# Layer 0's main attention: projecting the later head pairs during the units of the pair ahead

## The chip, the cores and the metric

One Trainium2 chip, all 8 of its cores. Each core computes one of the 8 rows of the batch by itself, 512 tokens of 128 features, and no core talks to another. The metric is the device time of the slowest core, in microseconds (us); lower is better.

## What is computed

The program is a four-layer network. The change touches one branch of layer 0: softmax attention with 16 heads of 64 features and rotary position, in bf16. Layer 0's other branch is a two-layer local attention with a gated MLP, in f32, on the same normalised input, and both are added to x:

```python
q = input_embeds @ Wq.T + bq          # k and v alike
q, k = _apply_rope(split_heads(q), split_heads(k))   # q*cos + rotate_half(q)*sin
scores = jnp.einsum('bhqd,bhkd->bhqk', q, k) * scale
attn = jax.nn.softmax(scores, axis=-1)
out = jnp.einsum('bhqk,bhkd->bhqd', attn, v)
return out.transpose(0, 2, 1, 3).reshape(B, S, 1024) @ Wo.T + bo
# layer 0:
x = x + _L0_attn_ref(xn, ...) + _L0_ffn_ref(xn, ...)
```

## The kernel before

Features lie on the 128 partitions, tokens along the free axis. Two heads fill 128 partitions, so the 16 heads are 8 pairs, numbered c. `rotate_half` is made by a second product with permuted weights (`wqp`, `wkp`), so q of a pair is two 128x512 products, rounded to bf16 by ScalarE, then biased, multiplied by cos and sin and added by VectorE. That is a rotation here: two TENSOR_SCALAR (L563), two TENSOR_TENSOR (L567) and one add (L571).

Main attention (class `Attention`) is a list of steps, the same list on every engine. Its first 20 steps project: 16 make q or k of a pair, 4 make v (biased at L577). Then come 64 units, one for each head and block of 128 queries. A unit's score matmul (L486) runs on PE; DVE takes the row maximum out of PSUM (L594) and subtracts it (L597); ACT takes the exponential (L517) and its sum (L527); DVE inverts two sums at once (L611); POOL scales the row (L541); SP transposes it by DMA; PE multiplies a head's four blocks with v (L475) eight steps behind the score. A pair's finished heads are copied out of PSUM by DVE (L584) and go through the output projection (`output`, L494), which accumulates over pairs in the PSUM bank `y_ps`. Score matmuls and projections share two PSUM banks `s_ps`.

Local attention (`LocalLayer`, twice) is a list of steps too: 8 projections with q/k normalisation (PE L721, L729, L735; DVE L938, L946, L954; POOL L841, L843), a stretch that spreads the norms of k and makes v (PE L748, L757), 16 group steps of windowed softmax (PE L773; DVE L979, L983, L987; ACT L897, L906; POOL L853), and a tail of output projection, layer norm and MLP.

What sets the order is `share`: it goes through the two lists by their `COSTS` tables and takes the next step of the lane that has used the smaller share of its own total. Each engine is given the same merge, fixed when the program is built; each engine runs its queue in order, and semaphores make it wait. So a matmul of one branch that waits holds the other branch's matmuls behind it.

```python
COSTS = [1.6] * NP + [1.55] * NU + [1.0] * OUT + [3.0]
lane = min(going, key=lambda g: (g[2] + 0.5 * g[1][0]) / g[3] if g[1] else 1.0)
```

Layer 0 falls into eight stages, four for each local layer, cut here where the local branch's work on the engine that waits begins: projections (stages 1 and 5), spreading and v (2 and 6), groups with the first part of the tail (3 and 7), the rest of the tail (4 and 8). Layers 1 to 3 follow behind a barrier.

Of the kernel before, what the change touches and what calls it, by code (L numbers as in the profile page):

```python
# [370 lines left out]
class Attention:  # L371
# [65 lines left out]
    def tensor(self, pe):  # L437
# [12 lines left out]
        for c in range(C0):  # L450
            for pair in (("wq", "wqp"), ("wk", "wkp")):
                for name in pair:
                    product(wb(name)[:, c * P:(c + 1) * P], xn[:, :])
                yield
# [42 lines left out]
    def scalar(self, act):  # L497

        for m in range(self.NP):
            for i in range(2):  # L500
# [2 lines left out]
                if n < 4 * C0:
                    if m >= 2 and i == 0:
                        act.wait_ge(self.qk_ready, m - 1)
                    dst = self.rot[m % 2][:, i, :]
# [38 lines left out]
    def vector(self, dve):  # L545
# [9 lines left out]
        for m in range(self.NP + 1):  # L555
            n = m - 1
            if 0 <= n < 2 * C0:
                c, which = divmod(n, 2)
                r = rot[n % 2]
                dve.wait_ge(self.proj_copied, 2 * n + 2)  # L560
                for i in range(2):
                    col = (2 * which + i) * C0 + c
                    ins = dve.tensor_scalar(r[:, i, :], r[:, i, :], bias[:, col:col + 1], 1.0 if which else D0 ** -0.5,  # L563
                                            ALU.add, ALU.mult)
                done(ins)
                for i in range(2):
                    ins = dve.tensor_tensor(r[:, i, :], r[:, i, :], wb("sin" if i else "cos"), ALU.mult)  # L567
                ins.then_inc(self.rotated, 1)
                dve.wait_ge(self.rotated, n + 1)
                dst = (self.kk if which else self.q)[:, c, :]  # L570
                dve.tensor_tensor(dst, r[:, 0, :], r[:, 1, :], ALU.add).then_inc(self.qk_ready, 1)  # L571
            elif n >= 2 * C0:
                t = n - 2 * C0
# [2033 lines left out]
```

## Time and profile before

| what | us |
|---|---|
| three runs: median, lowest, highest | 696.63, 694.81, 711.41 |
| the profiled execution, slowest core | 695.35 |
| its span, first to last instruction, core 1 | 693.6 |
| layer 0's last DVE instruction ends | 285.21 |

The profile is of one execution on the slowest core. Starts are us from the span's start. Busy shares say how full an engine was in a stretch; who waited for whom is read from the timelines, where a bracket gives the idle time before an instruction and what ended it. L numbers are lines of the kernel.

### The profile page before, as it was taken

To read this page: it belongs to the slowest core of one execution; us is meant where nothing else is said; L and a number is where in the kernel's file an instruction comes from. 1 tells how busy PE (TensorE), PEld (TensorE's weight loads), DVE (VectorE), ACT (ScalarE), POOL (GpSimd) and SP (SyncE) were. 2 spreads that over 40 slices of the span, in tenths; PEclk is the share of its full clock that TensorE was granted. 3 is DMA by queue.
4 is the path that set the end of the run, shared out by engine and by line. 5 is a ranking of instruction groups with operands and counts; after the bars stand their busy time and mean duration, and the time that the engine had idled before them with its cause. 6 is when DMAs were issued, how large, how long until landed. Compare 5 with 4: busy or idle time off the path is not lost. (4 is left out here: it accounts for less than half of the span.)

```text
span 693.6 us, 6827 instructions; the slowest of 8 cores (690.5 to 693.6 us)
## 1 busy us (share of the span) xinstructions
PE 565.2 (81%) x1761; PEld 262.5 (38%) x1761; DVE 509.3 (73%) x994; ACT 341.4 (49%) x712; POOL 280.9 (41%) x266
## 2 busy tenths in 40 slices
PE   3878787879889887789999979993888387788776
PEld 2444343424444433444445443342452133233322
DVE  3898796667767884458795634959539879999995
ACT  0436688564577994132222125541425966745530
POOL 0472244425934453000000001410001489998995
PEclk9998697789985999769999997995859579988988
DMA  8940002221231222311121000000120224342220
GB/s 237 357 159 0 1 17 46 54 46 32 39 68 33 39 61 62 106 64 45 55 83 46 0 1 0 0 1 1 34 87 3 61 61 121 62 124 58 61 62 15
DMA packets 43270, 41.64 MB, mean 60 GB/s; under 512 B 35776, under 2 KB 36032, under 8 KB 42592
## 3 DMA queue, kind: packets, MB, share of 16 engines
q1 hardware_dynamic: 43232, 41.21, 22.2%
q8 instruction: 15, 0.25, 0.1%
q14 instruction: 23, 0.19, 0.1%
HBM read 32.48 MB, written 0.33 MB: 47 GB/s over the span
## 5 line engine op out<-in xcount | busy, mean ns | idle before, releaser
L2149 DVE TENSOR_TENSOR_SCAN s_ss_st<-s_ss_da,s_banks 128x512 f32<-128x512 f32 x64 | 74.6, 1207 | 1.1
L541 POOL TENSOR_SCALAR s_exps<-s_exps,s_inv 128x512 bf16<-128x512 bf16 x64 | 45.1, 712 | 59.5 <-DVE s_inv L611 59.5
L853 POOL TENSOR_TENSOR s_loc_work<-s_loc_work,s_loc_tot 128x384 f32<-128x384 f32 x32 | 27.9, 872 | 51.5 <-DVE s_loc_tot L987 51.5
L594 DVE TENSOR_SCALAR_CACHE_REDUCE s_scores<-s_att_s 128x512 bf16<-128x512 f32 x64 | 43.5, 680 | 5.6 <-PE s_att_s L486 5.5
L268 POOL TENSOR_TENSOR s_sc_n_rstd<-s_sc_n_var,held_pack 128x4 f32<-128x4 f32 x3 | 3.0, 1007 | 101.7 <-DVE s_sc_n_var L262 101.7
L2286 PE MATMUL s_banks<-s_hid,s_experts 128*128 128x512 f32 x64 | 34.0, 657 | 11.9 <-DVE s_norm_cen L2348 11.9
L2185 POOL TENSOR_TENSOR s_ss_hc<-s_ss_st,s_ss_cs 128x512 f32<-128x512 f32 x32 | 40.8, 1274 | 6.7 <-DVE s_ss_st L2149 6.7
L517 ACT ACTIVATE s_exps<-s_scores 128x512 bf16<-128x512 bf16 x64 | 39.9, 623 | 6.7 <-DVE s_scores L597 6.4
L1387 DVE TENSOR_TENSOR s_hid<-s_gate,s_u_ps 128x512 f32<-128x512 f32 x32 | 22.0, 686 | 24.7 <-PE s_u_ps L1306 21.7
L527 ACT ACTIVATE s_junk_act<-s_exps 128x512 bf16<-128x512 bf16 x64 | 39.6, 619 | 0.1
L2190 POOL TENSOR_TENSOR s_ss_hc<-s_ss_st,s_ss_cs 128x512 f32<-128x512 f32 x31 | 39.5, 1274 | 0.0
L1999 PE MATMUL s_banks<-s_ss_hc,held_pack 128*128 128x512 f32 x64 | 35.1, 633 | 2.3 <-POOL s_ss_hc L2190 1.5
L1333 ACT ACTIVATE s_gate<-s_g_ps 128x512 f32<-128x512 f32 x32 | 18.4, 595 | 37.2 <-PE s_g_ps L1274 33.6
L1274 PE MATMUL s_g_ps<-xn,s_experts 128*128 128x512 f32 x64 | 35.9, 648 | 0.0
L2278 PE MATMUL s_banks<-xn,s_experts 128*128 128x512 f32 x64 | 34.3, 672 | 1.8 <-ACT s_hid L2315 1.8
L2315 ACT ACTIVATE s_hid<-s_banks,held_pack 128x512 f32<-128x512 f32 x32 | 21.9, 687 | 28.2 <-PE s_banks L2278 28.2
L1306 PE MATMUL s_u_ps<-s_weighted_x,s_experts 128*128 128x512 f32 x64 | 33.8, 610 | 0.8 <-DVE s_weighted_x L1380 0.8
L843 POOL TENSOR_TENSOR s_loc_rn<-s_loc_ss,held_pack 128x8 f32<-128x8 f32 x16 | 27.6, 1725 | 11.9 <-DVE s_loc_ss L938 11.9
L486 PE MATMUL s_att_s<-s_att_k,s_att_q 64*128 64x512 bf16 x64 | 25.9, 420 | 7.8 <-DVE s_scores L594 4.5
L509 ACT ACTIVATE s_rot<-s_att_s 128x512 bf16<-128x512 f32 x32 | 17.3, 595 | 28.5 <-PE s_att_s L447 26.5
L773 PE MATMUL s_loc_bank<-s_loc_k,s_loc_q 64*128 64x192 f32 x128 | 24.9, 434 | 6.9 <-DVE s_loc_work L979 6.2
L979 DVE SCALAR_TENSOR_TENSOR s_loc_work<-s_loc_bank,s_loc_rn,held_pack_early 128x192 f32<-128x192 f32 x64 | 23.4, 406 | 8.6 <-PE s_loc_bank L773 8.4
(456 smaller groups left out, 1387.7 us busy)
## 6 DMA issues: line engine op xcount, KB each, us to landing
s_ss_cs<-held_c SPq DMA_DIRECT2D x32, 256.0 KB, 3.7
s_experts<-in_moe SPq DMA_DIRECT2D x8, 768.0 KB, 4.3
held_pack<-in_pack SPq DMA_DIRECT2D x1, 4947.5 KB, 40.5
s_experts<-in_moe SPq DMA_DIRECT2D x8, 512.0 KB, 5.7
held_pack_early<-in_pack_early SPq DMA_DIRECT2D x1, 3050.0 KB, 26.2
held_pack_early<-in_pack_early SPq DMA_DIRECT2D x1, 1357.0 KB, 9.3
held_packb<-in_packb SPq DMA_DIRECT2D x1, 1320.2 KB, 14.4
held_pack_early<-in_pack_early SPq DMA_DIRECT2D x1, 1024.0 KB, 17.2
```

The costliest lines, as they stand in the source:

```text
L517: act.activation(self.ex[:, u % self.EXPS, :], self.sc[:, u % self.SCORES, :], ACT.Exp).then_inc(self.e_ready, 1)
L527: act.activation(self.junk_act[:, :], self.ex[:, u % self.EXPS, :], ACT.Copy, accum_out=self.stat(self.tot, u)).then_inc(self.summed_act, 1)
L541: pool.tensor_scalar(row, row, self.stat(self.inv, u), 1.0, ALU.mult, ALU.mult).then_inc(self.scaled, 1)
L594: dve.tensor_scalar(row, self.s_ps[u % 2][:, :], 1.0, MASKED, ALU.mult, ALU.max, accum_out=top).then_inc(self.s_copied, 1)
L1274: pe.matmul(self.g_ps[m % 2][:, :], self.ring[:, e % self.SLOTS, n * P:(n + 1) * P], self.k.xn[:, :], start=True, stop=True).then_inc(self ...
L1306: pe.matmul(self.u_ps[m % 2][:, :], self.ring[:, e % S, DFF + n * P:DFF + (n + 1) * P], self.xs[:, e, :], start=True, stop=True).then_inc( ...
L1999: pe.matmul(y, w("ident"), self.hc[:, j % self.HCS, 1, :], start=False, stop=(n == N_STATE - 1)).then_inc(self.ysum, 1)
L2149: dve.tensor_tensor_scan(self.st[:, r, c, way], self.da[:, u % self.DEEP, c, way], self.dbu[:, c, way], 0.0, ALU.mult, ALU.add).then_inc(s ...
L2185: pool.tensor_tensor(self.hc[:, h, 0, :], self.st[:, r, 0, :], row, ALU.mult).then_inc(self.hc0_out, 1)
L2190: pool.tensor_tensor(self.hc[:, h, 1, :], self.st[:, r, 1, :], row, ALU.mult).then_inc(self.hc1_out, 1)
L2278: pe.matmul(self.h_ps[m % 2], self.ring[:, e % S, n * P:(n + 1) * P], k.xn[:, :], start=True, stop=True).then_inc(self.h_in, 1)
L2286: ins = pe.matmul(self.y_ps, self.ring[:, e % S, DFF + c * P:DFF + (c + 1) * P], self.hid[:, e % self.PAIR, c, :], start=(c == 0), stop=(c ...
```

## The change

Only pair 0's q and k, and v, are projected ahead of the units now: `NP` falls from 20 steps to 6. The q and k of pair c are made during the 8 units of pair c-1. In unit r of those 8 PE makes one of the four products behind its score matmul (r = 0, 2, 3, 5, table `LATE`), into `y_ps`; ACT rounds it at r = 1, 3, 4, 6 (`COPIED`); DVE rotates q at r = 4 and k at r = 7 (`ROTATED`). The four products use one bank, so each but a pair's first waits for the copy of the one before. As `y_ps` is taken until pair 7 is projected, `output` of pairs 0 to 5 moves to unit steps 56 to 61. The rounding and rotating code is otherwise the same, moved into helpers. `COSTS` changes with it, and so the merge.

```diff
-    NP = 4 * C0 // 2 + NT
+    NP = 2 + NT
+    PAIR = 2 * NT
+    LATE = {0: 0, 2: 1, 3: 2, 5: 3}
+    COPIED = {1: 0, 3: 1, 4: 2, 6: 3}
+    ROTATED = {4: 0, 7: 1}
-    COSTS = [1.6] * NP + [1.55] * NU + [1.0] * OUT + [3.0]
+    COSTS = [1.2] * NP + [1.9] * NU + [1.0] * OUT + [3.0]
...
+    FIRST = 4 + 2 * NT
+    def late(self, c, m):
+        return self.FIRST + 4 * (c - 1) + m
...
-            u = i - self.OUT
-            if u >= 0 and u % (2 * NT) == 2 * NT - 1:
-                self.output(pe, u // (2 * NT))
+            for c in range(C0):
+                if i == max(self.PAIR * (c + 1) - 1 + self.OUT, self.PAIR * (C0 - 1) + c):
+                    self.output(pe, c)
...
+                c, r = i // self.PAIR + 1, i % self.PAIR
+                if c < C0 and r in self.LATE:
+                    m = self.LATE[r]
+                    if c > 1 or m:
+                        pe.wait_ge(self.proj_copied, self.late(c, m))
+                    pe.matmul(self.y_ps[:, :], wb(("wq", "wqp", "wk", "wkp")[m])[:, c * P:(c + 1) * P], xn[:, :],
+                              start=True, stop=True).then_inc(self.proj_ready, 1)
...
     def output(self, pe, c):
+        if c == 0:
+            pe.wait_ge(self.proj_copied, self.late(C0 - 1, 3) + 1)
...
+            c, r = i // self.PAIR + 1, i % self.PAIR
+            if c < C0 and r in self.COPIED:
+                m = self.COPIED[r]
+                act.wait_ge(self.proj_ready, self.late(c, m) + 1)
+                if m % 2 == 0:
+                    act.wait_ge(self.qk_ready, 2 * (c - 1) + m // 2 + 1)
+                self.rounded(act, self.y_ps, m)
...
+            c, r = i // self.PAIR + 1, i % self.PAIR
+            if c < C0 and r in self.ROTATED:
+                self.rotate(dve, c, self.ROTATED[r])
...
-                if u == 0:
-                    dve.wait_ge(self.qk_ready, 2 * C0)
```

What moves, at two places. DVE where the first local layer's projections begin, before (`rot0` and `rot1` are the two halves' buffers of main attention, `loc_work` is the local branch):

```order
L563 TENSOR_SCALAR s1_rot0<-s1_rot0,s1_bias32 128x512 x2
L567 TENSOR_TENSOR s1_rot0<-s1_rot0,held_packb 128x512 x2
L571 TENSOR_TENSOR s1_att_q<-s1_rot0 128x512
L946 SCALAR_TENSOR_TENSOR s1_loc_work<-s1_loc_bank2,held_pack_early 128x512
L954 SCALAR_TENSOR_TENSOR s1_loc_work<-s1_loc_bank0,held_pack_early 128x512
L563 TENSOR_SCALAR s1_rot1<-s1_rot1,s1_bias32 128x512 x2
L567 TENSOR_TENSOR s1_rot1<-s1_rot1,held_packb 128x512 x2
L571 TENSOR_TENSOR s1_att_k<-s1_rot1 128x512
L938 TENSOR_SCALAR s1_loc0_ss<-s1_loc_bank3 128x8
L946 SCALAR_TENSOR_TENSOR s1_loc_work<-s1_loc_bank2,held_pack_early 128x512
```

and now, with line numbers shifted by the new code (L644, L649, L653 are the rotation, L593 adds v's bias, L980, L988 and L972 are the local L946, L954 and L938):

```order
L644 TENSOR_SCALAR s1_rot0<-s1_rot0,s1_bias32 128x512 x2
L649 TENSOR_TENSOR s1_rot0<-s1_rot0,held_packb 128x512 x2
L653 TENSOR_TENSOR s1_att_q<-s1_rot0 128x512
L644 TENSOR_SCALAR s1_rot1<-s1_rot1,s1_bias32 128x512 x2
L649 TENSOR_TENSOR s1_rot1<-s1_rot1,held_packb 128x512 x2
L653 TENSOR_TENSOR s1_att_k<-s1_rot1 128x512
L980 SCALAR_TENSOR_TENSOR s1_loc_work<-s1_loc_bank2,held_pack_early 128x512
L988 SCALAR_TENSOR_TENSOR s1_loc_work<-s1_loc_bank0,held_pack_early 128x512
L593 TENSOR_TENSOR s1_att_v<-s1_att_v,held_packb 128x1024
L972 TENSOR_SCALAR s1_loc0_ss<-s1_loc_bank3 128x8
L980 SCALAR_TENSOR_TENSOR s1_loc_work<-s1_loc_bank2,held_pack_early 128x512
```

Pair 0's second rotation stands ahead of the local work, and the third is gone from this place; v's bias stands there. PE later in the same projections, before (L447 is a projection of main attention; L721, L729, L735 are local):

```order
L721 MATMUL s1_loc_bank1<-h,held_pack_early 128x512
L729 MATMUL s1_loc_bank3<-held_pack_early,s1_loc_work 128x2 x4
L735 MATMUL s1_loc_bank2<-h,held_pack_early 128x512
L447 MATMUL s1_att_s0<-xnb,held_packb 128x512
L447 MATMUL s1_att_s1<-xnb,held_packb 128x512
L721 MATMUL s1_loc_bank0<-h,held_pack_early 128x512
L729 MATMUL s1_loc_bank3<-held_pack_early,s1_loc_work 128x2 x4
L735 MATMUL s1_loc_bank2<-h,held_pack_early 128x512
```

and now (L755, L763, L769 are the local three, L497 a score matmul, L504 a late product):

```order
L497 MATMUL s1_att_s1<-s1_att_k,s1_att_q 128x512
L755 MATMUL s1_loc_bank0<-h,held_pack_early 128x512
L763 MATMUL s1_loc_bank3<-held_pack_early,s1_loc_work 128x2 x4
L769 MATMUL s1_loc_bank2<-h,held_pack_early 128x512
L497 MATMUL s1_att_s0<-s1_att_k,s1_att_q 128x512
L504 MATMUL s1_att_y<-xnb,held_packb 128x512
L755 MATMUL s1_loc_bank1<-h,held_pack_early 128x512
L763 MATMUL s1_loc_bank3<-held_pack_early,s1_loc_work 128x2 x4
L769 MATMUL s1_loc_bank2<-h,held_pack_early 128x512
```

Two projections a step have become a score matmul, or a score matmul and one late product.

## Rows read from the trace of the kernel before

**Rows 1.** Busy time by engine in eight stages of layer 0: us and instructions (x); PEclk, DMA.
```profile
core 1: us, PE busy (x) PEld busy (x) DVE busy (x) ACT busy (x) POOL busy (x), PEclk, DMA share, GB/s
22.08:55.33 33.25, 24.28 (x110) 13.05 (x108) 32.70 (x66) 12.98 (x25) 21.52 (x16) 0.99 0.63 218
55.33:70.35 15.02, 13.69 (x56) 8.02 (x56) 12.90 (x37) 11.37 (x22) 1.61 (x1) 0.80 0.00 1
70.35:127.47 57.12, 47.02 (x218) 21.94 (x219) 41.40 (x125) 44.04 (x132) 23.29 (x28) 0.76 0.14 29
127.47:160.75 33.28, 27.25 (x69) 11.06 (x70) 22.41 (x66) 20.06 (x43) 9.18 (x13) 0.79 0.21 44
160.75:189.92 29.17, 26.67 (x116) 13.86 (x115) 23.36 (x56) 15.23 (x37) 26.02 (x23) 1.00 0.15 28
189.92:205.39 15.47, 13.18 (x55) 7.11 (x55) 9.74 (x30) 10.82 (x25) 6.99 (x9) 0.87 0.33 67
205.39:261.00 55.61, 48.66 (x234) 23.10 (x234) 43.98 (x138) 46.76 (x144) 27.94 (x37) 0.82 0.25 48
261.00:285.21 24.21, 17.37 (x54) 7.71 (x53) 13.77 (x31) 8.09 (x17) 4.95 (x8) 0.93 0.19 39
```

**Rows 2.** DVE's timeline in stage 1: start, duration, instruction.
```profile
35.84 0.61 DVE L563 TENSOR_SCALAR s_rot<-s_rot,s_bias 128x512 bf16<-128x512 bf16 x2
36.48 1.71 DVE L567 TENSOR_TENSOR s_rot<-s_rot,held_packb 128x512 bf16<-128x512 bf16 x2
...
38.64 0.74 DVE L946 SCALAR_TENSOR_TENSOR s_loc_work<-s_loc_bank,held_pack_early 128x512 f32<-128x512 f32 x1
...
39.95 0.60 DVE L563 TENSOR_SCALAR s_rot<-s_rot,s_bias 128x512 bf16<-128x512 bf16 x2
```

**Rows 3.** PE's timeline in the same stretch; in brackets the idle time before it.
```profile
38.87 1.02 PE L729 MATMUL s_loc_bank<-held_pack_early,s_loc_work 128*128 128x2 f32 x8 [0.84 <-DVE s_loc_ss L938]
```

**Rows 4.** POOL's timeline in stage 5.
```profile
178.04 1.26 POOL L841 TENSOR_TENSOR s_loc_k<-s_loc_work 128x512 f32<-128x512 f32 x1
179.27 1.66 POOL L843 TENSOR_TENSOR s_loc_rn<-s_loc_ss,held_pack 128x8 f32<-128x8 f32 x1
```

**Rows 5.** PE's timeline: the first matmul of stage 2 and of stage 6.
```profile
55.33 2.04 PE L757 MATMUL s_loc_bank<-held_pack_early,h 128*128 128x512 f32 x2 [1.29 <-DVE s_loc_ss L938]
...
189.92 1.13 PE L757 MATMUL s_loc_bank<-held_pack_early,h 128*128 128x512 f32 x2 [2.40 <-POOL s_loc_k L841]
```

**Rows 6.** Costliest groups of layer 0: busy us, mean ns of one; idle before.
```profile
L594 DVE TENSOR_SCALAR_CACHE_REDUCE s_scores<-s_att_s 128x512 bf16<-128x512 f32 x64 | 43.5, 680 | 5.6 <-PE s_att_s L486 5.5
...
L527 ACT ACTIVATE s_junk_act<-s_exps 128x512 bf16<-128x512 bf16 x64 | 39.6, 619 | 0.1
...
L597 DVE TENSOR_SCALAR s_scores<-s_scores,s_top 128x512 bf16<-128x512 bf16 x64 | 26.2, 409 | 2.3
...
L509 ACT ACTIVATE s_rot<-s_att_s 128x512 bf16<-128x512 f32 x32 | 17.3, 595 | 28.5 <-PE s_att_s L447 26.5 <-DVE s_att_q L571 1.6 <-DVE s_att_k L571 0.3
...
L577 DVE TENSOR_TENSOR s_att_v<-s_att_v,held_packb 128x1024 bf16<-128x1024 bf16 x4 | 2.7, 671 | 0.0
```

**Rows 7.** DVE's timeline in stage 2: two rotations with POOL idle, their first instruction.
```profile
55.10 0.60 DVE L563 TENSOR_SCALAR s_rot<-s_rot,s_bias 128x512 bf16<-128x512 bf16 x2
...
56.88 0.61 DVE L563 TENSOR_SCALAR s_rot<-s_rot,s_bias 128x512 bf16<-128x512 bf16 x2
```

**Rows 8.** Busy time, columns as in rows 1, in a stretch of group steps of stage 3.
```profile
86.94:108.20 21.26, 16.93 (x116) 8.99 (x116) 19.39 (x59) 19.47 (x64) 10.25 (x14) 1.00 0.08 17
```

**Rows 9.** The whole timeline around 94 us: a score matmul and the next exponential.
```profile
94.18 0.39 PE L486 MATMUL s_att_s<-s_att_k,s_att_q 64*128 64x512 bf16 x1
...
94.78 0.62 ACT L517 ACTIVATE s_exps<-s_scores 128x512 bf16<-128x512 bf16 x1
```

**Rows 10.** DMA issues: KB of one and us from issue to landing.
```profile
held_packb<-in_packb SPq DMA_DIRECT2D x1, 768.0 KB, 18.5
```

**Rows 11.** SP's queue: the issue of that load.
```profile
3.05 1.19 SPq L2442 DMA_DIRECT2D held_packb<-in_packb  x1
```

More of the change, by code:

```diff
@@ L448, in product @@
             n += 1
[L450 to L454, printed above, removed]
+        for pair in (("wq", "wqp"), ("wk", "wkp")):
+            for name in pair:
+                product(wb(name)[:, 0:P], xn[:, :])
+            yield
         self.k.need(pe, "att_v")
@@ L482, in tensor @@
                 if i == 0:
-                    pe.wait_ge(self.proj_copied, n)
+                    pe.wait_ge(self.proj_copied, self.FIRST)
                 if i >= 2:
@@ L502, in scalar @@
                 act.wait_ge(self.proj_ready, n + 1)
[L503 to L506, printed above, removed]
-                else:
-                    dst = self.v[:, (n - 4 * C0) // 2, i * T:(i + 1) * T]
-                act.activation(dst, self.s_ps[n % 2][:, :], ACT.Copy).then_inc(self.proj_copied, 1)
+                if n < 4:
+                    self.rounded(act, self.s_ps[n % 2], n)
+                else:
+                    act.activation(self.v[:, (n - 4) // 2, i * T:(i + 1) * T], self.s_ps[n % 2][:, :],
+                                   ACT.Copy).then_inc(self.proj_copied, 1)
             yield
         for i in range(self.STEPS):
+            c, r = i // self.PAIR + 1, i % self.PAIR
[5 more added lines that the diff above has]
+                self.rounded(act, self.y_ps, m)
             u = i - self.EXP
@@ L530, in scalar, with rounded @@
         yield
+    def rounded(self, act, bank, m):
+        act.activation(self.rot[m // 2][:, m % 2, :], bank[:, :], ACT.Copy).then_inc(self.proj_copied, 1)
     def gpsimd(self, pool):
@@ L548, in vector @@
         done = Chain(dve, self.dve_done)
-        bias, rot = self.bias, self.rot
+        bias = self.bias
         k.need(dve, "att_qk")
@@ L556, in vector @@
             n = m - 1
[L557 to L573, printed above, removed]
+            if 0 <= n < 2:
+                self.rotate(dve, 0, n)
+            elif n >= 2:
+                t = n - 2
                 if t == 0:
@@ L619, in vector, with rotate @@
         yield
+    def rotate(self, dve, c, which):
+        wb, r = self.k.w, self.rot[which]
+        dve.wait_ge(self.proj_copied, 2 * which + 2 if c == 0 else self.late(c, 2 * which + 1) + 1)
+        for i in range(2):
+            col = (2 * which + i) * C0 + c
+            ins = dve.tensor_scalar(r[:, i, :], r[:, i, :], self.bias[:, col:col + 1], 1.0 if which else D0 ** -0.5,
+                                    ALU.add, ALU.mult)
+        ins.then_inc(self.rotated, 1)
+        dve.wait_ge(self.rotated, 4 * c + 2 * which + 1)
+        for i in range(2):
+            ins = dve.tensor_tensor(r[:, i, :], r[:, i, :], wb("sin" if i else "cos"), ALU.mult)
+        ins.then_inc(self.rotated, 1)
+        dve.wait_ge(self.rotated, 4 * c + 2 * which + 2)
+        dst = (self.kk if which else self.q)[:, c, :]
+        dve.tensor_tensor(dst, r[:, 0, :], r[:, 1, :], ALU.add).then_inc(self.qk_ready, 1)
 def shift_tokens(eng, dst, src):
```

## The prediction

> **What bounds the kernel now.** I first cut layer 0 into its eight stages and asked for each engine's busy time in each, then read the timelines of the engines that are full. Layer 0 ends at 285.21 of the 693.6 us span; the 408.4 us behind it are the same instructions, so the change is worth what it does to the first 285. In [rows 1] the reader is to see that no engine is full everywhere, and that the full one changes. In stage 1 (first local projections) DVE is busy 32.70 of 33.25 us while ACT has 12.98. In stage 5, the second local layer's projections, DVE has slack (23.36 of 29.17) and PE (26.67) and POOL (26.02) are full, though ten units of main attention lie in it. In stages 3 and 7 ACT and DVE are the fullest, and in the best-packed stretch of stage 3 both are over 90% [rows 8]. The rest of stages 3, 4, 7 and 8 is a chain of the local tail with gaps on every engine.
>
> Stage 1 is full because every local projection stands next to one rotation. One period is 39.95 - 35.84 = 4.11 us [rows 2]: the rotation takes 2.8 of it (35.84 to 38.64), the local work 1.3. PE's timeline in the same stretch waits 0.84 us a period for DVE [rows 3].
>
> **The change part by part.** By the order of the two programs 16 rotations stay 16 and 64 units stay 64; only places change. Before, 15 rotations lay up to the end of stage 2 and one in stage 3. Now two stand ahead of stage 1, one each in stages 1 and 2, six in stages 3 and 4, two in stage 5, one in stage 6 and three in stage 7. Units go from 0 to 9 in stages 1 and 2, and fall from 27 to 25 in stages 3 and 4, 10 to 9 in stage 5, 5 to 3 in stage 6, 20 to 16 in stage 7; stage 8 keeps 2.
>
> Stage 1. Seven periods lose the rotation. What is late next is PE: 4.11 - 0.84 = 3.27 us of its own work a period [rows 2, 3], which keeps its size, as two projections become a score or a v product and a late one (second pair of order pieces). POOL's work is less, 1.26 + 1.66 = 2.92 us [rows 4]; its scalings of units stand behind all of it. Gain 7 x 0.84 = 5.9 us. Pair 0's second rotation now stands ahead of the first local product: a rotation with POOL idle takes 56.88 - 55.10 = 1.78 us [rows 7], a loss of 1.8. At the end PE's first matmul of stage 2 waited 1.29 us for DVE's L938, which stood behind a rotation [rows 5]; now it should wait for POOL instead, as in stage 6, and I take the 1.3 as gained. Sum -5.4 us. Bounds: with stage 5's measured length, 29.17 for 33.25, the gain is 4.1 - 1.8 = 2.3; with POOL's 2.92 as the period it is 7 x 1.19 - 1.8 + 1.3 = 7.8.
>
> v's products come some 50 us earlier and need their weights. That load is issued at 3.05 us and lands 18.5 us later [rows 10, 11], at 21.6; the first v product stands behind the local products whose result DVE takes up at 22.08 at the earliest [rows 1]. I cost it at nothing; a wait there could be a few tenths of a us.
>
> Stage 2 becomes like stage 6, which holds five units: 15.02 against 15.47 us. It gets four; I take +0.4.
>
> Stages 3 and 4, 90.4 us together. On DVE a unit costs 0.68 + 0.41 = 1.09 us and v's bias 0.67 [rows 6]. A rotation costs between 1.78 [rows 7] and 2.8 [rows 2]; I take the middle, 2.3, since POOL works through under half of these stages [rows 1]. DVE gets -2 x 1.09 + 5 x 2.3 - 4 x 0.67 = +6.6 us. It was busy 63.8 of 90.4 us. Where it was the bound (21.26 us, 91% [rows 8]) a quarter of that lands on the path, 1.6; the rest lies in the gaps of the chain. Two units fewer stand in the tail's queues, so I take +1.0. Bounds: -2 (the units leave the path and the rotations cost nothing) and +6.6 (all on the path).
>
> Stage 5: DVE +2 x 2.3 - 1.1 = 3.5, to 26.9 of 29.2 us; PE and POOL get slightly less. I take 0, bounds -1 and +3.5. Stage 6: two units less, one rotation more, -0.3, bounds -1 and +1.
>
> Stage 7: DVE -4 x 1.09 + 3 x 2.3 = +2.5 on 43.98 of 55.61 us; ACT, the fullest (46.76), gives back four units' exponential and sum and takes four copies of 0.60 [rows 6]. I take -0.5, bounds -3 and +2.5. Output projections of pairs 0 to 5 gather here and in the last tail; they read finished heads, and each is one matmul of the kind of a score, 0.39 us [rows 9]; five more are 2 us on PE's 48.66, in gaps. Stage 8: 0.
>
> Sum: -5.4 + 0.4 + 1.0 + 0 - 0.3 - 0.5 = -4.8 us, so 695.35 becomes 690.6 in the profiled execution. The runs' median, 696.63, is 1.3 above that execution; half way between them the forecast is 691 us. Two per cent of 696.63 is 13.9 us, about what a measurement of this kernel can tell from no change.
>
> **A rule weighed against the trace.** In rows 2 two multiplications of a rotation take 1.71 us, and a rotation 2.8, while POOL works; with POOL idle a rotation takes 1.78 [rows 7]. The Trainium skill, page "SBUF — State Buffer", section "Who interferes with whom", says that VectorE and GpSimd share a pair of ports: a VectorE instruction with two SBUF inputs, or in a two-port mode, and a GpSimd instruction that reads SBUF exclude each other, and the later one waits to the end. The rows agree. By that rule alone every rotation that meets POOL's work would cost the upper price, which is the second rival.
>
> **The rivals.**
> First, the gain is kept and more comes. Stage 7's groups get fewer units (16 in place of 20), ACT is as full as DVE there [rows 8], and a unit takes ACT an exponential and a sum of 0.62 us each [rows 6, 9]. Then stage 7 gives 3 us, stages 3 and 4 give 2, stage 1 its upper 7.8: about 683 to 681, say 682. Against it: DVE's load rises in just these stages.
>
> Second, no change. Ten or more rotations go where POOL is active and cost 2.8; stage 5 has POOL busy 26.02 of 29.17 us, stage 3 23.29 of 57.12 [rows 1]. DVE then gets +9.1 in stages 3 and 4 and +4.5 in stage 5; with 2.5 and 2 of it on the path and 1 in stage 7, the sum is -5.4 + 0.4 + 5.5 - 0.3 = +0.2, so 696. For it: DVE is over 90% in the packed groups. By the port rule this is what happens everywhere.
>
> Third, slower: PE's queue held by the single bank. A late product waits for ACT's copy of the one before, and PE runs nothing else meanwhile, the local matmuls included. The second-to-third product is the tightest: PE is to issue it in the same unit in which ACT copies. In the groups PE's score ended at 94.57, and ACT's next attention instruction started at 94.78 [rows 9]; a copy of 0.60 put there ends at 95.38, 0.8 us after PE is ready. There are 7 pairs x 3 such waits = 21. If 14 of them cost 0.8 on the path it is +11.2, and the sum is +6.4: 702. It decides from 4.8 / 21 = 0.23 us a wait. Against it: in the projections ACT has half its time free and copies before PE comes by, and elsewhere PE has gaps that the wait can use.
>
> That the change does not do what it says can be left out: the order shows the later rotations inside the units.
>
> **How the numbers follow.** Forecast 691, own range 686 to 694: 0.50. First rival, 682: 0.17. Second, 696: 0.20. Third, 702: 0.13. Of each outer rival about half is left out, 0.08 below 681 and as much above 703 with the forecast's own tail; the bounds of the parts alone would reach from about 681 to beyond 703 if they all fell on one side. Faster by over 2% means below 682.7: most of the first rival, 0.15. Slower by over 2% means above 710.6: 0.03, the third rival with nearly all its waits on the path. Same 0.82.
>
> **What would show it.** Right: stage 1's period near 3.3 us with PE waiting for nothing of DVE's, stage 2's first spreading matmul some 5 us earlier and released by POOL, DVE over 90% in the group steps, stages 5 to 8 within 2 us of their old lengths. Stage 1 wrong: a period of 3.6 or more. The third rival: PE idle ahead of the late products with ACT's rounding as releaser, over 5 us in total. The second: rotations in stages 3 and 5 at 2.8 us and those stages longer by 2 us or more each. The forecast as a whole is wrong if layer 0 ends before 272 or behind 291 us.

## The result, and the profile after

The changed kernel took 711.43 us (median of 10 runs, 709.33 to 715.03), the kernel before 696.23 us in the same series: a ratio of 1.022, with a 95% interval of 1.019 to 1.025. Measured once more beside three experiments it was 1.0225 (1.0203 to 1.0246). It is slower by about 15 us, where 691 had been forecast. Executions in which the cores of one die stood at a lower clock than the others are left out of all comparisons here, and so are the four cores of run c1 that did.

Busy time by engine in the eight stages of layer 0 of the changed kernel, on its slowest core (span 710.1 us); the lines answer to [rows 1].

```profile
core 2: us, PE busy (x) PEld busy (x) DVE busy (x) ACT busy (x) POOL busy (x), PEclk, DMA share, GB/s
23.83:51.57 27.74, 22.49 (x98) 12.29 (x97) 23.20 (x48) 13.09 (x24) 21.79 (x16) 0.92 0.69 235
51.57:67.59 16.02, 13.45 (x51) 7.05 (x51) 9.73 (x28) 10.54 (x24) 5.68 (x7) 0.82 0.16 33
67.59:133.53 65.94, 54.98 (x232) 25.55 (x232) 48.88 (x143) 46.73 (x140) 25.20 (x32) 0.74 0.19 37
133.53:167.55 34.02, 24.98 (x66) 10.25 (x66) 22.04 (x65) 18.51 (x39) 7.76 (x11) 0.80 0.17 36
167.55:197.18 29.63, 27.19 (x113) 13.89 (x111) 27.29 (x62) 15.41 (x35) 24.88 (x21) 0.95 0.12 19
197.18:211.57 14.39, 13.65 (x58) 6.89 (x58) 8.87 (x27) 10.81 (x26) 5.74 (x8) 0.87 0.29 59
211.57:274.25 62.68, 52.38 (x231) 24.16 (x230) 46.31 (x139) 44.65 (x136) 25.43 (x34) 0.75 0.17 34
274.25:298.46 24.21, 17.37 (x54) 7.75 (x53) 13.78 (x31) 8.10 (x17) 4.55 (x7) 0.93 0.18 38
```

Read against [rows 1], stage by stage: the first local step starts 1.75 us later; stage 1 is 5.5 us shorter; stage 2 is 1.0 longer, stage 3 8.8, stage 4 0.7, stage 5 0.5; stage 6 is 1.1 shorter; stage 7 is 7.1 longer; stage 8 is the same. That is +13.25 at the end of layer 0, and the instructions behind it, unchanged, take 411.6 us for 408.4. So the gain of stage 1 came, and the two group stages, 3 and 7, took back three times as much; layer 0 ends at 298.46 us, past the 291 that was to tell the forecast wrong. In stage 7 no engine's work explains this: DVE has 2.33 us more, ACT 2.11 less, PE 3.72 more, part of it at a lower clock (0.75 for 0.82), and the stage is 7.1 longer. DVE's busy share of the stage fell from 79% to 74%; over 90% in the group steps was to be a sign that the forecast held.

What happens there shows at the head of stage 7: DVE's timeline, and below it the next group's instruction on PE, ACT and POOL (start, duration, idle time before it and its releaser in brackets).

```profile
212.23 0.55 DVE L1017 TENSOR_REDUCE s_loc_nm<-s_loc_work 128x2 f32<-128x384 f32 x1
212.70 0.61 DVE L644 TENSOR_SCALAR s_rot<-s_rot,s_bias 128x512 bf16<-128x512 bf16 x2
213.34 0.76 DVE L649 TENSOR_TENSOR s_rot<-s_rot,held_packb 128x512 bf16<-128x512 bf16 x2
214.13 0.42 DVE L653 TENSOR_TENSOR s_att_k<-s_rot 128x512 bf16<-128x512 bf16 x1
214.48 0.68 DVE L611 TENSOR_SCALAR_CACHE_REDUCE s_scores<-s_att_s 128x512 bf16<-128x512 f32 x1
...
215.21 0.35 DVE L614 TENSOR_SCALAR s_scores<-s_scores,s_top 128x512 bf16<-128x512 bf16 x1
215.47 0.74 DVE L1013 SCALAR_TENSOR_TENSOR s_loc_work<-s_loc_bank,s_loc_rn,held_pack_early 128x192 f32<-128x192 f32 x2
```

```profile
212.25 0.60 PE L807 MATMUL s_loc_bank<-s_loc_k,s_loc_q 64*128 64x192 f32 x4 [0.21 <-DVE s_loc_work L1013]
216.27 1.01 PE L807 MATMUL s_loc_bank<-s_loc_k,s_loc_q 64*128 64x192 f32 x4 [3.42 <-DVE s_loc_work L1013]
...
216.83 0.45 ACT L931 ACTIVATE s_loc_work<-s_loc_work,s_loc_nm 128x192 f32<-128x192 f32 x1 [3.03 <-DVE s_loc_nm L1017]
...
216.96 0.83 POOL L887 TENSOR_TENSOR s_loc_work<-s_loc_work,s_loc_tot 128x384 f32<-128x384 f32 x1 [4.12 <-DVE s_loc_tot L1021]
```

PE has the next group's scores ready at 212.85 (212.25 + 0.60). DVE takes them up at 215.47, because a rotation (212.70 to 214.55) and the unit behind it stand ahead of L1013 in DVE's queue. Meanwhile PE idles 3.42 us, ACT 3.03 and POOL 4.12: each waits for DVE, and none runs anything else. The Trainium skill, page "TensorE: Matmul & The Clock Gate", section "Architectural detail: the array is 16× 32×32, not 1× 128×128", says that ScalarE's and VectorE's queues are strict FIFO; the trace agrees, as L1013, ready for 2.6 us, passes nothing. The same four score matmuls take 0.60 us ahead of the gap and 1.01 behind it: the granted clock stood at 1.00 (2.4 GHz) ahead of it and at 0.50 (1.2 GHz) behind it (columns as in [rows 1]).

```profile
211.57:212.90 1.33, 1.07 (x6) 0.39 (x5) 1.30 (x5) 0.89 (x4) 1.27 (x2) 1.00 0.24 51
216.27:217.28 1.01, 1.00 (x4) 0.50 (x4) 0.60 (x2) 0.45 (x2) 0.33 (x1) 0.50 0.00 0
```

The waits of PE in stage 7, first of the kernel before, then of the changed one (total us, times, longest us):

```profile
PE s_loc_bank L773 <- DVE s_loc_work L979: 2.7, 4, 1.7
```
```profile
PE s_loc_bank L807 <- DVE s_loc_work L1013: 7.6, 5, 3.4
```

And over all of layer 0, the late products, their roundings and the rotations by line (busy us, mean ns of one, idle before):

```profile
L559 ACT ACTIVATE s_rot<-s_att_y 128x512 bf16<-128x512 f32 x28 | 16.5, 588 | 1.8 <-PE s_att_y L504 1.8
L504 PE MATMUL s_att_y<-xnb,held_packb 128*128 128x512 bf16 x28 | 12.7, 452 | 0.9 <-ACT s_rot L559 0.9
L649 DVE TENSOR_TENSOR s_rot<-s_rot,held_packb 128x512 bf16<-128x512 bf16 x28 | 13.6, 525 | 0.5
L644 DVE TENSOR_SCALAR s_rot<-s_rot,s_bias 128x512 bf16<-128x512 bf16 x28 | 12.4, 486 | 0.0
```

PE waited 0.9 us in all for a rounding ahead of a late product: the single bank, the forecast's way to a slower kernel, is not what happened.

### The profile page after: what moved, and what is told of

The parts are those of the page before. It is cut to its first block and busy times, and to the rows that moved or that the text cites. A ratio compares the mean times of both kernels' runs of the same rounds, so it can differ in the third digit from the quotient of the medians.

```text
span 710.1 us, 6826 instructions; the slowest of 8 cores (696.8 to 710.1 us)
## 1 busy us (share of the span) xinstructions
PE 578.0 (81%) x1761; PEld 266.6 (38%) x1761; DVE 509.8 (72%) x994; ACT 341.4 (48%) x712; POOL 280.3 (39%) x266
## 5 line engine op out<-in xcount | busy, mean ns | idle before, releaser
L1421 DVE TENSOR_TENSOR s_hid<-s_gate,s_u_ps 128x512 f32<-128x512 f32 x32 | 22.0, 686 | 24.7 <-PE s_u_ps L1340 21.6
L497 PE MATMUL s_att_s<-s_att_k,s_att_q 64*128 64x512 bf16 x64 | 28.3, 443 | 13.0 <-DVE s_scores L611 9.8
L807 PE MATMUL s_loc_bank<-s_loc_k,s_loc_q 64*128 64x192 f32 x128 | 27.2, 480 | 10.8 <-DVE s_loc_work L1013 9.7
L2312 PE MATMUL s_banks<-xn,s_experts 128*128 128x512 f32 x64 | 34.4, 673 | 1.8 <-ACT s_hid L2349 1.8
L1340 PE MATMUL s_u_ps<-s_weighted_x,s_experts 128*128 128x512 f32 x64 | 33.9, 611 | 0.8 <-DVE s_weighted_x L1414 0.8
L1013 DVE SCALAR_TENSOR_TENSOR s_loc_work<-s_loc_bank,s_loc_rn,held_pack_early 128x192 f32<-128x192 f32 x64 | 23.5, 409 | 13.8 <-PE s_loc_bank L807 13.6
L931 ACT ACTIVATE s_loc_work<-s_loc_work,s_loc_nm 128x192 f32<-128x192 f32 x64 | 28.3, 446 | 7.7 <-DVE s_loc_nm L1017 7.7
L832 PE MATMUL s_loc_bank<-held_pack,s_loc_work 128*128 128x128 f32 x112 | 26.7, 374 | 4.5 <-POOL s_loc_work L887 4.5
## 6 DMA issues: line engine op xcount, KB each, us to landing
held_pack_early<-in_pack_early SPq DMA_DIRECT2D x1, 3050.0 KB, 26.2
held_packb<-in_packb SPq DMA_DIRECT2D x1, 1320.2 KB, 14.2
```

What stands on the lines that cost most here:

```text
L1340: pe.matmul(self.u_ps[m % 2][:, :], self.ring[:, e % S, DFF + n * P:DFF + (n + 1) * P], self.xs[:, e, :], start=True, stop=True).then_inc( ...
L2312: pe.matmul(self.h_ps[m % 2], self.ring[:, e % S, n * P:(n + 1) * P], k.xn[:, :], start=True, stop=True).then_inc(self.h_in, 1)
```

## The experiments

The theories: 1, a rotation among the groups lengthens the chain of the local groups because it stands ahead of it in DVE's queue; 2, the late products and their roundings hold PE and ACT; 3, the new places of units, v products and outputs cost by themselves. The table holds the lengths of the stages (cut as in [rows 1]) and of what lies behind layer 0, in us, as medians over the eight cores of the profiled execution, that execution's time, and the ratio to the kernel before with its 95% interval, where there is one. From core to core stages 4 and 6 of the kernel before have two pairs of lengths, 30.9 with 16.6 and 33.3 with 15.5; differences of 2 us in stage 4 are read with that in mind.

| kernel | us | ratio | 1 | 2 | 3 | 4 | 5 | 6 | 7 | 8 | behind |
|---|---|---|---|---|---|---|---|---|---|---|---|
| before | 695.35 | 1 | 33.2 | 14.4 | 56.6 | 30.9 | 30.0 | 16.6 | 55.6 | 24.2 | 408.3 |
| changed | 711.87 | 1.022 (1.019–1.025) | 27.7 | 15.6 | 64.0 | 33.9 | 29.6 | 14.4 | 62.7 | 24.2 | 411.7 |
| a1 short rotations | 692.83 | 0.996 (0.993–0.999) | 25.8 | 14.4 | 58.0 | 32.5 | 29.3 | 15.6 | 57.7 | 24.0 | 409.5 |
| a2 no products, roundings | 705.56 | 1.010 (1.007–1.013) | 27.7 | 14.9 | 61.9 | 33.7 | 29.6 | 14.2 | 59.6 | 24.2 | 411.5 |
| a3 no late work | 674.90 | 0.968 (0.962–0.973) | 26.7 | 13.4 | 52.4 | 29.9 | 27.8 | 13.3 | 52.4 | 24.3 | 406.9 |
| a4 outputs at the end | 696.98 | 1.000 (0.998–1.003) | 33.2 | 14.4 | 56.7 | 33.9 | 30.0 | 16.6 | 55.8 | 24.2 | 408.3 |
| b2 changed, bias in rounding | 711.32 | 1.015 (1.000–1.030) | 28.2 | 15.3 | 60.5 | 31.7 | 29.2 | 15.5 | 59.4 | 25.0 | 408.3 |
| b3 before, bias in rounding | 689.89 | 0.995 (0.978–1.012) | 28.1 | 13.0 | 56.0 | 33.3 | 29.2 | 15.5 | 55.6 | 24.2 | 408.7 |
| d1 before, bias on ACT | 703.16 | none | 30.1 | 18.6 | 56.5 | 32.1 | 29.9 | 16.5 | 55.6 | 24.2 | 409.7 |
| d2 six rotations more | 707.75 | 1.018 (1.015–1.021) | 33.3 | 14.3 | 56.4 | 30.9 | 37.3 | 16.2 | 64.9 | 24.3 | 406.3 |
| d3 rotations in pieces | 704.35 | 1.013 (1.010–1.017) | 26.2 | 14.5 | 62.7 | 31.9 | 30.0 | 16.4 | 61.4 | 25.0 | 408.6 |
| d4 changed, again | 713.01 | 1.022 (1.020–1.025) | 27.7 | 15.3 | 65.0 | 34.0 | 29.6 | 14.4 | 62.7 | 24.2 | 411.6 |
| e1 no roundings | 707.02 | none | 27.7 | 15.1 | 63.2 | 33.7 | 30.0 | 14.0 | 62.6 | 24.2 | 406.6 |
| e2 one product | 706.60 | 1.015 (1.007–1.022) | 27.7 | 15.9 | 63.0 | 34.4 | 30.5 | 15.2 | 59.4 | 24.7 | 408.9 |
| e3 part of the bias on ACT | 695.37 | 0.996 (0.993–0.999) | 29.6 | 13.7 | 56.2 | 33.3 | 29.5 | 16.0 | 55.7 | 24.2 | 409.9 |
| e4 the same six in pieces | 708.04 | 1.015 (1.011–1.019) | 33.3 | 14.5 | 56.9 | 33.3 | 33.2 | 16.1 | 60.5 | 24.2 | 409.4 |

**a1 to a4: one part at a time.** a1 leaves out four of five instructions of the late rotations:

```diff
     def rotate(self, dve, c, which):
...
+        if c:
+            dve.tensor_tensor((self.kk if which else self.q)[:, c, :], r[:, 0, :], r[:, 1, :],
+                              ALU.add).then_inc(self.qk_ready, 1)
+            return
```

> The changed kernel with the 14 rotations of pairs 1 to 7 cut to their last addition: four of five DVE instructions are left out, the waits, products, copies and places stay. Theory 1, the rotations lengthen the chain of the local groups because they stand ahead of it in DVE's queue: stages 3 and 7 fall by about 6 us each, back to 57 and 56, and the time to about 698. Theory 2, PE held by the late products' single bank and ACT by the copies: these stay as they are, stages 3 and 7 stay within 2 us of 63, time about 708. Theory 3, the new places of units and outputs cost by themselves: the same as theory 2, about 708.

a2 empties the tables of late products and roundings:

```diff
-    LATE = {0: 0, 2: 1, 3: 2, 5: 3}
-    COPIED = {1: 0, 3: 1, 4: 2, 6: 3}
+    LATE = {}
+    COPIED = {}
```

> The changed kernel without the 28 late products on PE and their 28 roundings on ACT; the 14 late rotations stay at full length and turn what lies in their tile. Theory 1 (rotations in DVE's queue): stages 3 and 7 stay within 2 us of 63, time about 708. Theory 2 (single bank, copies): stages 3 and 7 fall by 5 us or more each, time about 699. Theory 3 (places alone): no change beyond 2 us, 709.

a3 empties ROTATED too; POOL fills q and k of pairs 1 to 7 at the start.

> The changed kernel without late products, roundings and rotations; pairs 1 to 7 use q and k filled with zeros at the start. Only the new places of units, v products and outputs are left of the change. Theory 1: as with the rotations cut, stages 3 and 7 at 56 to 57, time about 697. Theory 2: the same, about 697, but then most of the gain shows already without products. Theory 3 (places alone): stages 3 and 7 stay above 60, time above 703.

a4 is the kernel before with the changed kernel's condition for the outputs:

```diff
-            u = i - self.OUT
-            if u >= 0 and u % (2 * NT) == 2 * NT - 1:
-                self.output(pe, u // (2 * NT))
+            for c in range(C0):
+                if i == max(2 * NT * (c + 1) - 1 + self.OUT, 2 * NT * (C0 - 1) + c):
+                    self.output(pe, c)
```

> The kernel before with one part of the change alone: the output projections of pairs 0 to 5 wait for the last units. Theories 1 and 2: within 1.5 us of before, 695 to 698. Theory 3, if the outputs are what costs in stage 7: stage 7 longer by 3 us or more, time 700 or more.

Shortening the rotations took 18 us off (711.43 to 693.56, medians), by the table 12.4 of it in stages 3, 4 and 7; leaving out products and roundings took 6.6 (to 704.86), between what theories 1 and 2 expected. Theory 3 falls: the new places alone (a3) make stages 3 and 7 shorter than before, 52.4 each, and the outputs at the end cost nothing (a4). That a3 reaches 675 and not 697 was expected by nobody: of its q and k being zeros, and of its higher clock (0.87 in both group stages), a part may come. The rows of stages 3, 4 and 7, first of a2 (rotations, no products), then of a3:

```profile
67.20:130.40 63.20, 50.80 (x224) 24.13 (x224) 49.12 (x143) 42.91 (x132) 24.59 (x32) 0.76 0.18 38
130.40:164.19 33.79, 24.64 (x61) 10.60 (x61) 22.04 (x64) 16.82 (x35) 7.75 (x11) 0.75 0.17 36
...
208.02:267.94 59.92, 48.30 (x228) 23.44 (x226) 46.10 (x139) 42.70 (x132) 25.37 (x34) 0.80 0.18 36
```
```profile
65.18:117.57 52.39, 43.26 (x224) 21.14 (x224) 39.98 (x124) 42.56 (x132) 24.71 (x32) 0.87 0.24 41
117.57:147.46 29.89, 23.86 (x61) 10.38 (x61) 18.47 (x54) 16.58 (x35) 7.53 (x11) 0.78 0.27 49
...
188.59:240.93 52.34, 44.18 (x228) 21.33 (x226) 39.83 (x123) 42.46 (x132) 25.37 (x34) 0.87 0.20 40
```

From the table, stage 7 then adds up as 55.6 - 3.2 (four units fewer) + 7.2 (three rotations) + 3.1 (products and roundings) = 62.7, and stages 3 and 4 as 87.5 - 5.2 (two units, one rotation and v's biases fewer) + 13.3 (six rotations) + 2.3 = 97.9. The terms are differences of runs whose granted clocks differ too (stage 7: 0.82, 0.87, 0.80, 0.75), so each holds some of the clock's effect. A rotation costs 2.4 us of time in stage 7 and 2.2 in stages 3 and 4; in DVE's instructions it is 2 x 0.486 + 2 x 0.525 + 0.46 = 2.5 us. Nearly all of it lands on the path.

**d2, e4: the price by itself.** d2 adds six rotations on a tile that nobody reads any more to the kernel before, three in stage 5 and three among the groups of stage 7; e4 adds the same instructions one by one over the units.

```diff
+    EXTRA = (29, 32, 35, 43, 49, 52)
...
         for i in range(self.STEPS):
+            if i in self.EXTRA:
+                r = rot[0]
...
```

> The kernel before with six rotations more, on a tile that nobody reads any more: three with units in stage 5 and three with units among the groups of stage 7. Nothing else is changed, no late products, no other places. If a rotation among the groups costs its whole length there, stage 7 goes from 55.6 to 62 or 63 us (2.2 to 2.4 each), and stage 5, where DVE has slack, from 29.2 or 30.0 by less than 1 us each, to 32 at most. If the prediction's quarter were right, stage 7 would stay below 57.5.

> The kernel before with the work of six rotations more on DVE, cut into single instructions: fifteen over the nine units of stage 5, fifteen over the first twelve units of stage 7. As whole rotations they cost stage 7 9.2 us (55.6 to 64.8) and stage 5 3.0 or 7.3. If the sum of DVE's work counts, stage 7 is again at 63 or more. If the block's length counts, stage 7 is below 60 and stage 5 gets less than 3.

Stages 5 and 7 of d2, then stage 7 of e4:

```profile
160.21:192.44 32.23, 27.57 (x114) 13.82 (x115) 29.61 (x69) 13.83 (x34) 26.40 (x23) 0.97 0.13 28
...
208.55:273.35 64.80, 51.68 (x232) 24.12 (x234) 51.61 (x153) 47.29 (x144) 28.84 (x38) 0.76 0.22 44
```
```profile
208.98:269.44 60.46, 50.28 (x234) 22.65 (x234) 50.98 (x152) 47.29 (x144) 29.46 (x38) 0.83 0.24 47
```

Three whole rotations gave DVE 51.61 - 43.98 = 7.6 us more in stage 7 [rows 1] and made it 9.2 longer: 3.1 each, more than their own length, where the forecast's quarter would have kept the stage below 57.5. In pieces, 7.0 us more of DVE made it 4.9 longer, between what the sum alone and the block alone were expected to give. So both count: about 0.7 us of time for each us of DVE work as such, and about half a us more for each us that stands in a block. With the blocks the granted clock was 0.76 (0.79 on five cores, which took 64.9), with the pieces 0.83, beside 0.82 before: the price of the pieces is not one of a lower clock. In stage 5, where DVE had 5.8 us to spare, three rotations cost 3.0 us on three cores (clock 0.97) and 7.3 on five (0.82): more than expected.

**d3, d4 (and b1, the same kernel as d3): the changed kernel with its rotations in pieces.** d3 replaces the table of rotations:

```diff
-    ROTATED = {4: 0, 7: 1}
+    PIECES = {2: ((0, 0),), 4: ((0, 1),), 5: ((0, 2), (1, 0)), 7: ((1, 1), (1, 2))}
```

> The changed kernel with each late rotation cut into pieces: bias and multiplication of a half in the unit after its rounding, the addition one unit later for q, so blocks of 0.4 to 1.8 us in four units of eight in place of two blocks of 2.3. The DVE work is the same. Theory 1a (every us that a rotation takes on DVE in the groups lands on the chain, wherever it stands): time within 3 us of the changed kernel's 711, stages 3 and 7 near 63. Theory 1b (it is the long unbroken block ahead of a local group that costs, and short ones would fit into the gaps): stages 3 and 7 fall by 3 us or more each, time 704 or less.

> The changed kernel with each late rotation cut into pieces, once more beside the changed kernel on one chip. The DVE work is the same. If the length of an unbroken block matters, stage 1 is near 26.2, stage 7 is 3 us or more shorter than the changed kernel's at the same clock, and the time 5 us or more below the changed kernel's. If only the sum of DVE's work matters, both are within 3 us.

> The changed kernel itself, beside its cut form on the same chip: 711 us, stage 3 at 63 to 66, stage 7 at 62.7 on most cores and 59.9 on a core with the higher clock there.

Beside the changed kernel on one chip it was 1.013 for 1.022, medians 5.6 us apart; by the table 1.5 less in stage 1, 4.4 in stages 3 and 4, 1.3 in stage 7 and 3.0 behind layer 0, and 2.0 more in stage 6. By these medians neither expectation holds as it stands. But the cores stood at different clocks: at 0.86 stage 7 took 57.0 us on two cores of d3 and 59.9 on the one core of d4 that had it, 2.9 less. As in e4, block and sum share the price. In its first run (b1) the profiled execution took 708.60 us, ratio 1.013 (1.005–1.021).

**e1, e2: product or rounding?** e1 leaves out the roundings, e2 all late products but one.

> The changed kernel without the 28 late roundings on ACT; the late products stay on PE, the rotations turn what lies in their tile. Without both it was 705.3, 6.1 less than the changed kernel. If ACT's roundings are what costs: 705 to 706, stage 7 near 60. If PE's products are: 710 to 712, stage 7 near 62.7. If both share it: 708.

> The changed kernel without 27 of the 28 late products on PE; ACT rounds the same bank each time, the rotations stay. If ACT's roundings are what costs: 710 to 712, stage 7 near 62.7. If PE's products are: 705 to 706, stage 7 near 60. If both share it: 708.

Not told apart. Layer 0 ended at 294.2 us in e1, 294.6 in e2, 289.5 in a2 with neither, and 295.0 in the changed kernel (medians over cores). Each alone gives 1 us or less there, both 5.5, and what e1 and e2 gain beyond that lies behind layer 0. In stage 7 alone e1 stayed at 62.6 and e2 fell to 59.4, which points at the products; but the changed kernel itself took 59.9 there on core 5, at a clock of 0.86 (e2: 0.80 to 0.83), so that is not shown either.

**c1: what lies behind layer 0.** A pause on DVE ahead of layer 0's last addition, in the kernel before:

```diff
+                pause = Chain(dve, paused)
+                for _ in range(24):
+                    pause(dve.memset(att.junk[:, :], 0.0))
                 dve.tensor_tensor(k.x[:, :], k.x[:, :], u.y[:, :], ALU.add).then_inc(added, 1)
```

> The kernel before with a pause: 24 fills of an unused tile one after another on DVE ahead of layer 0's last addition, about 6 to 10 us, nothing else. What lies behind that addition is the same, 408.3 us long before and 411.7 on most cores of the changed kernel. If the 3.3 us of the changed kernel behind layer 0 come from where the TensorE clock stands when layer 0 ends, the length behind the addition moves here too, by 1 us or more on most cores. If not, it stays at 408.3 within 0.3 us.

The pause took 9.28 us. What lies behind it took 409.1, 409.1, 409.1 and 408.9 us on the four cores that are compared (2, 3, 6 and 7), where it had been 408.3 or 408.4 on all: a pause alone moves it, by 0.6 to 0.8 us, less than the 1 us that was expected if the clock's standing counts and more than the 0.3 if not. The changed kernel's own cores show more: with the same instructions seven of them took 411.6 or 411.7 us behind layer 0, and core 5 took 403.1. The 20 us that begin 230 us behind layer 0's end, in the kernel before, on core 2 and on core 5 of the changed one (columns as in [rows 1]):

```profile
515.21:535.21 20.00, 17.61 (x39) 5.26 (x37) 14.82 (x23) 11.76 (x22) 3.14 (x4) 0.91 0.01 2
```
```profile
528.46:548.46 20.00, 18.04 (x34) 6.04 (x32) 10.62 (x17) 11.48 (x21) 2.90 (x4) 0.74 0.00 0
```
```profile
523.69:543.69 20.00, 17.41 (x41) 5.18 (x39) 18.39 (x31) 12.07 (x22) 3.15 (x4) 1.00 0.06 12
```

With a granted clock of 0.91 there the part behind layer 0 is 408.4 us, with 0.74 411.6, with 1.00 403.1. This stretch alone does not set it: six other cores of the kernel before had 0.82 or 0.83 there, and 408.3 to 408.4 us.

**b2, b3, d1, e3: less work in a rotation.** If DVE's rotations cost, take work out of them. b2 and b3 put bias and scale into ACT's rounding, which leaves out the rounding between product and bias; d1 and e3 do them in a second ACT instruction, with all roundings kept. e3, by itself in stage 1:

```diff
+                if 1 <= m < self.SHARED:
+                    col = (2 * which + i) * C0 + c
+                    act.wait_ge(self.proj_copied, n + 1)
...
+                    act.activation(dst, dst, ACT.Identity,
+                                   bias=(self.bias if which else self.scaled_bias)[:, col:col + 1],
+                                   scale=1.0 if which else D0 ** -0.5).then_inc(self.biased, 1)
```

> The changed kernel with the bias and the scale of q and k put into ACT's rounding of the product: each rotation loses two of its five DVE instructions (0.61 to 1.17 us of about 2.3), ACT keeps its number of instructions. Theory 1: cutting four of five gave 17.9 us, so 1.28 for each late rotation; two of five are about 0.9 of the 1.9 us that were cut, so 14 x 0.6 = 8.5 us, time about 703, stages 3 and 7 near 60. A rival, that only the multiplications cost because they meet POOL's work: stays within 2 us of 711.

> The kernel before with the same edit: bias and scale in ACT's rounding, each rotation two DVE instructions shorter. In stage 1 a period of DVE is 4.11 us and loses about 1.0; PE's own 3.27 a period is next. Stage 1 goes from 33.2 to about 27.5 us and the time to about 691, the other stages stay within 1.5 us. If stage 1 is held by something else, it stays above 31 and the time above 694.

> The kernel before, with the bias and scale of q and k moved from DVE to a second instruction of ACT, behind the rounding and with the same two roundings as before. In stage 1 ACT is busy 12.98 of 33.25 us and gets about 0.6 us twice a period. With the bias in the rounding itself stage 1 took 28.1 us. Expected here: stage 1 at 28 to 29, stage 2 up to 2 us shorter, the rest as before; 690 us, 6 less than before and 21 less than the changed kernel. If ACT's second instruction stands in the way of the local squares, stage 1 stays above 31 and the time above 693.

> The kernel before, with bias and scale of nine of the sixteen rotations, those behind the first and ahead of stage 2, moved to a second ACT instruction; the other seven stay on DVE. With all sixteen moved stage 1 took 30.1 us for 33.2, but stage 2 took 18.6 for 14.4 and the first local step began 2.7 us later. Expected: stage 1 at 30 to 30.5, stage 2 at 14.4, the start as before, time 3 us less than the kernel before, 693 to 694. If the later stages shift with the clock, up to 3 us of that either way.

b3 confirms the reading of stage 1, 28.1 us, though its interval is too wide to size the whole. b2 goes the expected way in stages 3 and 7 (60.5, 59.4); it starts 2.4 us later, and its interval is too wide to size it. d1 was a miss: its stage 1 fell to 30.1, but in stage 2 ACT became the bound, and ACT's wait for the biases put the first local step off by 2.7 us. Stages 1 to 3 of d1, then 1 and 2 of e3, which moves only nine rotations:

```profile
24.18:53.89 29.71, 23.80 (x104) 12.66 (x104) 28.18 (x49) 24.82 (x42) 22.51 (x16) 1.00 0.67 223
53.89:72.16 18.27, 13.37 (x56) 6.44 (x55) 10.06 (x24) 17.91 (x32) 1.58 (x1) 0.91 0.00 0
72.16:133.53 61.37, 52.88 (x219) 24.58 (x220) 41.01 (x124) 46.00 (x135) 23.36 (x28) 0.67 0.13 27
```
```profile
21.90:51.84 29.94, 25.23 (x110) 13.53 (x109) 28.47 (x49) 24.79 (x42) 22.73 (x16) 0.96 0.70 237
51.84:66.07 14.23, 12.71 (x57) 7.64 (x56) 12.43 (x35) 11.69 (x23) 1.35 (x1) 0.85 0.00 0
```

In d1's stage 2 ACT is busy 17.91 of 18.27 us. e3, which leaves nothing out, is the only such version that comes out ahead of the kernel before, and by little: 0.996 (0.993–0.999), some 2.8 us, with stage 1 at 29.6. It moves nothing into the group stages.

## Why the prediction was wrong

**Stage 1: right in kind, two thirds in size.** Forecast -5.4 net, measured -5.5 + 1.75 at the start = -3.8 on the slowest cores, inside the bounds. The mechanism held: the first to the eighth local step took 22.08 to 50.98 before and 23.83 to 46.17 now, 6.6 us less for a forecast 5.9, and PE's waits for DVE ahead of L729 (now L763) all but went (us, times, longest):

```profile
PE s_loc_bank L729 <- DVE s_loc_ss L938: 7.1, 7, 1.7
```
```profile
PE s_loc_bank L763 <- DVE s_loc_ss L972: 0.3, 1, 0.3
```

The 1.3 us at the end that was "taken as gained" did not come: PE's first matmul of stage 2 was to be released by POOL and was again released by DVE's L972, for 3.58 us, since another late rotation (47.49 to 50.28) and a unit stand ahead of it; the stage's end is 1.05 us longer in place of 1.3 shorter.

```profile
51.57 2.05 PE L791 MATMUL s_loc_bank<-held_pack_early,h 128*128 128x512 f32 x2 [3.58 <-DVE s_loc_ss L972]
```

**Stages 3 and 4, and stage 7: the step that failed.** DVE's work was forecast at +6.6 and +2.5 us; it measured 48.88 + 22.04 - 63.81 = +7.1, and +2.33. Right. Then "a quarter of that lands on the path", the rest "in the gaps of the chain": +1.0 and -0.5 us. Measured: +9.6 and +7.1. Two things were wrong in that step. The busy share was read as the share that is on the path: DVE is busy 79% in stage 7 [rows 1], but it is idle because it waits for other links of the two branches' chains: there, in the kernel before, mostly for a unit's sum on ACT, and for the local group on PE and ACT (us, times, longest).

```profile
DVE s_inv L611 <- ACT s_junk_act L527: 4.9, 7, 1.7
DVE s_loc_work L979 <- PE s_loc_bank L773: 4.0, 4, 1.9
DVE s_loc_tot L987 <- ACT s_loc_work L897: 0.7, 1, 0.7
```

DVE comes up in the local chain at two points of every group (now L1013 with L1017, then L1021). A rotation queued there is put between two links of the chain, as at the head of stage 7, and the gaps do not swallow it (d2: 3.1 us each, e4: 0.7 of the work even in single instructions). And units given back were set against rotations in one DVE sum, though they weigh differently: four units less gave stage 7 3.2 us, three rotations took 7.2, products and roundings 3.1, each with its part of the clock's effect. The forecast had put these last at nothing, PE's in gaps and ACT's four copies against four units given back.

**A loss that no term held.** The mean granted clock of stage 7 was 0.82 before and 0.75 on seven cores of the changed kernel. At the head of the stage it was 1.00 ahead of PE's 3.42 us without work and 0.50 behind it, where the same matmuls took 1.01 us for 0.60. The Trainium skill, page "TensorE: Matmul & The Clock Gate", section "HAM oscillation — how this bites in real kernels", describes gaps between bursts of matmuls that drop the clock, so that the work behind them runs at the lower level; the trace agrees. What it costs can be read where the same stage ran at different clocks. Stage 7, columns as in [rows 1]: of the kernel before (core 7 of c1, whose pause comes later, and core 3 of e3, whose edit lies ahead), of the changed kernel on core 5, of d2 on core 7 and of d3 on core 3:

```profile
204.62:256.88 52.26, 43.86 (x234) 21.04 (x234) 43.94 (x137) 46.54 (x144) 27.93 (x37) 0.93 0.26 51
```
```profile
200.95:257.37 56.42, 49.34 (x234) 23.26 (x234) 44.25 (x137) 46.73 (x144) 27.90 (x37) 0.80 0.24 48
```
```profile
209.57:269.47 59.90, 47.32 (x231) 21.63 (x230) 46.35 (x138) 44.45 (x136) 25.37 (x34) 0.86 0.17 35
```
```profile
211.19:276.13 64.94, 51.24 (x234) 23.89 (x234) 51.61 (x153) 47.39 (x144) 28.84 (x38) 0.79 0.22 44
```
```profile
203.87:260.88 57.01, 47.99 (x234) 22.26 (x232) 47.02 (x136) 44.66 (x136) 25.63 (x34) 0.86 0.18 36
```

The kernel before took 52.3 us at 0.93, 55.6 at 0.82 [rows 1] and 56.4 at 0.80. Between the first two it would take some 54.4 at 0.86, and the changed kernel took 59.9: by this estimate about 5.5 of the 7.1 us come at an equal clock, and the rest goes with the lower one. d2 at 0.79 is 8.5 us above the kernel before at 0.80, and e4, which had 0.80 on three cores and took 60.4 there, 4.0: that a block costs more than its pieces is not the mean clock's doing, and why it does, no run shows.

**"The 408.4 us behind it are the same instructions."** They are, and took 3.2 us more. c1 shows that a pause alone shifts this part, by 0.6 to 0.8 us; that the 3.2 are the clock's is likely by the rows under c1, and not shown.

**The rivals.** First (more gain): no. Fewer units in stage 7 alone (a3) did give 3.2 us, but at a clock of 0.87 for 0.82; by the estimate above about half of that is the clock's. Second (rotations blocked by POOL, no net change): a multiplication took 0.525 us in the mean, 0.38 at the head of stage 7 (0.76 / 2) and 0.86 in [rows 2], so about a third were held, an estimate, and a rotation took 2.5 us in the mean, not 2.8; the stages grew by far more than this rival's 2.5 and 1. Third (single bank): PE waited 0.9 us in all, where over 5 were to show it. The slower outcome came from DVE's queue, which the forecast had weighed and priced too low, not from the rival that held the slower side. Stages 5, 6 and 8 stayed within 2 us as forecast, stage 5's DVE at 27.29 for 26.9.

**Open.** Whether product or rounding makes up the 2 to 3 us in stages 3 and 4 and in stage 7, why a block costs more than its pieces, and what sets the length of the part behind layer 0.

## What to carry to other kernels

A busy share below 100% is no room to put work into, where the engine's idle time is the other half of a dependent chain: look up how often the chain comes back to that engine in a round, and price anything queued there near its full length: here 0.7 us for each us in single instructions, 1.2 in whole rotations. Where another engine's own work stood close behind, the same rotation was cheaper (0.8 us in stage 1: 5.5 came back for seven). If work must go among steps that wait for each other, cut it into its smallest pieces: that took 5.6 us off the changed kernel.

## What was not expected of the hardware

The granted TensorE clock is a term of its own in a chain that PE is only a link of. Stage 3 has the same instructions in [rows 1], in b3 and in d1, but for two of DVE's and up to three of ACT's at its head, and took 57.1 us at a clock of 0.76, 54.3 at 0.84 and 61.4 at 0.67; with no instruction changed it took 59.0 at 0.71 on core 3 of c1. The same program behind layer 0 took 403.1 to 411.7 us, with clocks that differed. So part of what a layout gains or loses in one place shows up, or is undone, in instructions that were never touched, and a change of 1% in time needs the clock beside it.

Stage 3 of b3 and of c1 (the row of d1 stands above):

```profile
63.98:118.23 54.25, 43.74 (x219) 20.73 (x219) 40.79 (x123) 44.50 (x133) 23.30 (x28) 0.84 0.16 30
```
```profile
69.62:128.58 58.96, 49.68 (x218) 23.56 (x219) 41.49 (x125) 44.12 (x132) 23.30 (x28) 0.71 0.14 28
```
